# Six fields looked up by one-hot products, a ring of four pairs, and a third halved class

## What was changed

Fields 32 and 34 join the four looked-up fields, so 34 are gathered and the fifth gathered group has two fields instead of four. The three pairs of looked-up fields are spread over the 50 slots of two tiles, and their transposed values lie in a ring of four pairs. `hot_values` is done for every tile, for six fields, into the PSUM tile of the field transposes instead of that of the table products. The halved classes are 1, 3 and 5 instead of 1 and 4; all three use the second product buffer, which is half as large.

```diff
-HOT = (6, 23, 26, 30)
+HOT = (6, 23, 26, 30, 32, 34)
+HOT_ETS = PAIRS + 1
-HALVED = (1, 4)
+HALVED = (1, 3, 5)
...
-HOT_AT = [[-23 + 3 * k for k in range(PARTS)], [1 + 2 * k for k in range(PARTS)]]
-HOT_COPY_AT = [0, 16]
-HOT_FIRST = [[9 * p + k for k in range(PARTS)] for p in range(PAIRS)]
-HOT_FIRST_COPY_AT = [8, 17]
-HOT_FROM = [18, 19]
-HOT_V_AT = 18
-HOT_V_COPY_AT = [19, SLOTS + 1]
+HOT_AT = [[at + min(2 * k, 13) for k in range(PARTS)] for at in (-32, -17, 1)]
+HOT_COPY_AT = [-18, 0, 16]
+HOT_FIRST = [[at + k for k in range(PARTS)] for at in (-6, 2, 10)]
+HOT_FIRST_COPY_AT = [2, 10, 18]
+TABLE_AT = -8
+HOT_FROM = [17, 18, 19]
+HOT_V_AT, HOT_V_COPY_AT = 21, 22
...
-        et_hot = sb("et_hot", [P, HOTS, CHUNK])
+        et_hot = sb("et_hot", [P, HOT_ETS, 2, CHUNK])
-        prod = sb("prod", [P, 2, EMB, P])
+        prod = [sb("prod0", [P, EMB, P]), sb("prod1", [P, HALF, P])]
...
             def sources(t, g):
...
+                if g == B1 and t:
+                    pe.wait_ge(hot_v_ready, t)
...
             def hot_sources(c, p, k):
-                unit = PARTS * (2 * c + p) + k
+                unit = PARTS * (PAIRS * c + p) + k
                 if unit == 0:
                     pe.wait_ge(table_low, 1)
-                if k == 0 and p:
-                    pe.wait_ge(hot_copied, 2 * c + 1)
-                elif k == 0 and c:
-                    pe.wait_ge(hot_v_ready, 2 * c)
+                elif k == 0:
+                    pe.wait_ge(hot_copied, PAIRS * c + p)
...
-            def hot_values(c):
-                for p in range(PAIRS):
-                    pe.wait_ge(hot_in[p], 16 * (c + 1))
-                for h in range(2):
-                    for i in range(HOTS):
-                        last = mm(o_ps[:, 0, P * h + EMB * i:P * h + EMB * i + EMB],
-                                  et_hot[:, i, P * h:P * h + P].bitcast(F32R), pick_sb[:].bitcast(F32R),
-                                  start=h == 0 and i == 0, stop=True, skip_group_check=True)
+            def hot_values(t):
+                pe.wait_ge(e_copied, min(GROUPS * (t + 1) + 2, GROUPS * TILES))
+                for i in range(HOTS):
+                    last = mm(t_ps[:, 0:2, :].rearrange("p u x -> p (u x)")[:, EMB * i:EMB * i + EMB],
+                              hot_of(t, i), pick_sb[:].bitcast(F32R), start=i == 0, stop=True, skip_group_check=True)
                 last.then_inc(hot_v_done, 1)
+            def hot_of(t, i):
+                pair = PAIRS * (t // 2) + i // 2
+                return et_hot[:, pair % HOT_ETS, i % 2, P * (t % 2):P * (t % 2) + P].bitcast(F32R)
...
             def copy_hot(c, p):
-                act.wait_ge(hot_read, PARTS * (2 * c + p + 1))
-                if c:
-                    act.wait_ge(a_ready, PIECES * 2 * c)
-                copy(et_hot[0:64, 2 * p:2 * p + 2, :].bitcast(F32R), o_ps[0:64], ACT.Copy).then_inc(hot_copied, 1)
+                pair = PAIRS * c + p
+                act.wait_ge(hot_read, PARTS * (pair + 1))
+                if pair >= HOT_ETS:
+                    act.wait_ge(a_ready, PIECES * 2 * ((pair - HOT_ETS) // PAIRS + 1))
+                    act.wait_ge(hot_v_done, 2 * ((pair - HOT_ETS) // PAIRS + 1))
+                copy(et_hot[0:64, pair % HOT_ETS].bitcast(F32R), o_ps[0:64], ACT.Copy).then_inc(hot_copied, 1)
...
-                if n == -4:
+                if n == TABLE_AT:
```

More of the change, by code:

```diff
@@ L164, in hot_copies_at @@
     return out
-def chunk_at(n, at):
-    c, rest = divmod(n - at, 2 * SLOTS)
-    return c if rest == 0 and 0 <= c < CHUNKS else None
 def sums_at(n):
@@ L235, in build @@
         stage = [w1_flat[64 * (i % 2):64 * (i % 2) + 64, 1024 * (i // 2):1024 * (i // 2) + 1024] for i in range(STAGE)]
-        table_in = prod[0:PART, 1].rearrange("p e k -> p (e k)")[:, 0:HOTS * PARTS * EMB] \
+        table_in = prod[1][0:PART].rearrange("p e k -> p (e k)")[:, 0:HOTS * PARTS * EMB] \
             .rearrange("p (f k e) -> p f k e", f=HOTS, k=PARTS)
-        pick_in = prod[:, 1, EMB - 1, 0:EMB]
+        pick_in = prod[1][:, HALF - 1, 0:EMB]
         a_ps = psum("a_ps", [P, A_BANKS, 512])
@@ L267, in build @@
         hot_copied = sem("hot_copied")
-        hot_in = [sem(f"hot_in{p}") for p in range(PAIRS)]
+        hot_in = [sem(f"hot_in{i}") for i in range(HOT_ETS)]
         hot_v_done = sem("hot_v_done")
@@ L306, in hot_ids_of @@
             def hot_ids_of(c, p):
-                if 2 * c + p:
-                    sp.wait_ge(hot_distance, PARTS * (2 * c + p))
+                if PAIRS * c + p:
+                    sp.wait_ge(hot_distance, PARTS * (PAIRS * c + p))
                 sp.dma_start(hot_ids[0:PART], ids_hot[2 * p:2 * p + 2, CHUNK * c:CHUNK * c + CHUNK]
@@ L334, in hot_sources_of @@
             def hot_sources_of(c, p):
-                sp.wait_ge(hot_copied, 2 * c + p + 1)
-                sp.dma_start(et_hot[64:128, 2 * p:2 * p + 2, :], et_hot[0:64, 2 * p:2 * p + 2, :]).then_inc(hot_in[p], 16)
+                pair = PAIRS * c + p
+                n = pair % HOT_ETS
+                sp.wait_ge(hot_copied, pair + 1)
+                sp.dma_start(et_hot[64:128, n], et_hot[0:64, n]).then_inc(hot_in[n], 16)
             def dense_of(t):
@@ L360, in _ @@
                 for c, p, k in hot_at(n + 2):
-                    if k == PARTS - 1 and 2 * c + p + 1 < 2 * CHUNKS:
-                        hot_ids_of(c + p, 1 - p)
+                    if k == PARTS - 1 and PAIRS * c + p + 1 < PAIRS * CHUNKS:
+                        hot_ids_of(*divmod(PAIRS * c + p + 1, PAIRS))
                 for t, g in groups_at(n, COPY_AT):
@@ L447, in a_of @@
                         if HOT_FROM[p] == s and t % 2 == 0:
-                            pe.wait_ge(hot_in[p], 16 * (t // 2 + 1))
+                            pair = PAIRS * (t // 2) + p
+                            pe.wait_ge(hot_in[pair % HOT_ETS], 16 * (pair // HOT_ETS + 1))
                 halved = CLASS_OF[s] in HALVED
@@ L456, in a_of @@
                         if j < GATHERED:
-                            of = et[:, (GROUPS * t + j // GROUP) % ETS, j % GROUP, :]
+                            of = et[:, (GROUPS * t + j // GROUP) % ETS, j % GROUP, :].bitcast(F32R)
                         else:
-                            of = et_hot[:, j - GATHERED, P * (t % 2):P * (t % 2) + P]
-                        last = mm(a_ps[:, bank, column % 512:column % 512 + width], of.bitcast(F32R),
+                            of = hot_of(t, j - GATHERED)
+                        last = mm(a_ps[:, bank, column % 512:column % 512 + width], of,
                                   w_sb[:, at:at + width].bitcast(F32R), start=True, stop=True, skip_group_check=True)
@@ L474, in sums_of @@
                     else:
-                        of = prod[:, BUF_OF[k], e, 0:rows]
+                        of = prod[BUF_OF[k]][:, e, 0:rows]
                     last = mm(z_ps[0:rows, c % Z_BANKS, 0:P], of, id_sb[:], is_transpose=True,
@@ L526, in _ @@
                     hot_sources(c, p, k)
-                if (c := chunk_at(n, HOT_V_AT)) is not None:
-                    hot_values(c)
+                if (t := tile_at(n, HOT_V_AT)) is not None:
+                    hot_values(t)
                 for k in range(CLASSES):
@@ L577, in met_fields @@
                 if g == S1:
-                    last = copy(vt[:, :, at + SMALL:at + SMALL + 3], of[:, :, 0:3], ACT.Copy)
+                    last = copy(vt[:, :, at + SMALL:at + SMALL + size], of, ACT.Copy)
                 last.then_inc(v_ready, 1)
             def hot_distances(c, p, k):
-                unit = PARTS * (2 * c + p) + k
-                act.wait_ge(hot_ids_in, 16 * (2 * c + p + 1))
+                unit = PARTS * (PAIRS * c + p) + k
+                act.wait_ge(hot_ids_in, 16 * (PAIRS * c + p + 1))
                 if unit == 0:
@@ L598, in copy_hot @@
             def copy_hot(c, p):
-                act.wait_ge(hot_read, PARTS * (2 * c + p + 1))
-                if c:
-                    act.wait_ge(a_ready, PIECES * 2 * c)
-                copy(et_hot[0:64, 2 * p:2 * p + 2, :].bitcast(F32R), o_ps[0:64], ACT.Copy).then_inc(hot_copied, 1)
+                pair = PAIRS * c + p
+                act.wait_ge(hot_read, PARTS * (pair + 1))
[3 more added lines that the diff above has]
+                copy(et_hot[0:64, pair % HOT_ETS].bitcast(F32R), o_ps[0:64], ACT.Copy).then_inc(hot_copied, 1)
             def hot_met(t):
-                act.wait_ge(hot_v_done, t // 2 + 1)
+                act.wait_ge(hot_v_done, t + 1)
                 if t:
                     act.wait_ge(*products(t - 1, CLASSES - 1))
-                of = o_ps[:, 0, P * (t % 2):P * (t % 2) + P].rearrange("p (f e) -> p e f", f=HOTS)
-                copy(vt[:, :, V_S + SMALL - HOTS:V_S + SMALL], of, ACT.Copy).then_inc(hot_v_ready, 1)
+                of = t_ps[:, 0:2, :].rearrange("p u x -> p (u x)")[:, 0:EMB * HOTS].rearrange("p (f e) -> p e f", f=HOTS)
+                at = V_S + SMALL - HOTS
```

(15 more changed lines are left out.)

## What the kernel has to compute

```python
e = stack([tbl_f[ids[:, f]] for f in range(40)], axis=1)     # [2048, 40, 32]
I, J = np.triu_indices(40, k=1)                              # 780 pairs
z = einsum('bke,kef,bkf->bk', e[:, I], W, e[:, J])           # W [780, 32, 32]
h = concatenate([z, dense_ctx], axis=1)                      # [2048, 796]
h = maximum(h @ W_top1 + b_top1, 0)                          # 512
h = maximum(h @ W_top2 + b_top2, 0)                          # 256
y = h @ W_top3                                               # [2048, 1]
```

## Baseline

| | before |
|---|---|
| time, median of 3 runs | 820.96 us (820.59 to 821.35) |
| the profiled execution: its time, and its span | 822.8 us, 821.0 us |
| TensorE matmuls (PE), busy | 730.8 us, 89% |
| weight loads (PEld) | 685.3 us, 83% |
| VectorE (DVE) | 642.0 us, 78% |
| ScalarE (ACT) | 437.6 us, 53% |
| GpSimd (POOL) | 553.8 us, 67% |
| chain that ended last: PE, DVE, DMA | 72%, 7%, 5% |

### Its profile

One profiled execution on the slowest core, in us unless ns is written; L12 is line 12 of the kernel. 1 busy time (PEld: TensorE's weight loads), 2 busy tenths in 40 slices (PEclk: granted clock), 3 DMA queues, 4 the chain that ended last, 5 costly groups with the idle time before them and its releaser, 6 DMA issues.

```text
span 821.0 us, 15741 instructions
## 1 busy us (share of the span) xinstructions
PE 730.8 (89%) x5920; PEld 685.3 (83%) x5920; DVE 642.0 (78%) x1035; ACT 437.6 (53%) x907; POOL 553.8 (67%) x580
## 2 busy tenths in 40 slices
PE   0157899999998999899999999999999999989997
PEld 0046798889988998889989898898988899988987
DVE  3589878778886788788887888878887788877883
ACT  3798444745456455654556563663547455573311
POOL 6777777777777777776777767776777767772000
PEclk9999999999999999999999999999999999999999
DMA  8444312212122221321212221212112221221100
GB/s 182 137 127 130 81 40 47 58 41 53 34 53 46 53 55 22 72 44 47 47 40 58 46 54 28 62 43 56 40 41 64 40 51 34 52 49 43 26 8 1
DMA packets 68468, 45.33 MB, mean 55 GB/s; under 512 B 14022, under 2 KB 65514, under 8 KB 68266
## 3 DMA queue, kind: packets, MB, share of 16 engines
q1 hardware_dynamic: 49544, 34.78, 15.5%
q0 software_dynamic: 18432, 9.47, 8.0%
q10 hardware_dynamic: 418, 0.09, 0.1%
HBM read 23.31 MB, written 0.01 MB: 28 GB/s over the span
## 4 chain that ended last, share of the span: by engine, by line
PE 72%; DVE 7%; DMA 5%; ACT 4%; issue 3%; ACTq 0%; DVEq 0%
PE z_ps L476 30%; PE a_ps L460 21%; PE h_ps L493 9%; DMA hot_ids<-ids_hot_d 4%; PE t_ps L404 4%; PE h_ps L503 4%; PE o_ps L419 3%; DVE prod L745 3%; DVE prod L722 2%; DVE prod L734 2%; ACT hot L589 1%; PE h_ps L511 1%; PE o_ps L429 1%; ACT et_hot L602 1%; ACT vt L576 1%
## 5 line engine op out<-in xcount | busy, mean ns | idle before, releaser
L387 POOL DMA_INDIRECT raw<-tbl_d,ids_sb x576 | 553.6, 961 | 192.1 <-issue 169.1
L476 PE MATMUL z_ps<-id_sb,prod 128*128 128x128 f32 (+1 forms) x2560 | 344.6, 274 | 0.0
L460 PE MATMUL a_ps<-w_sb,et 128*128 128x256 f32 (+3 forms) x1152 | 299.5, 341 | 32.5 <-DVE prod L745 26.4
L476 PEld LDWEIGHTS z_ps<-id_sb,prod 128*128 128x128 f32 (+1 forms) x2560 | 292.8, 140 | 11.3
L460 PEld LDWEIGHTS a_ps<-w_sb,et 128*128 128x128 f32 x1152 | 178.7, 194 | 46.9 <-DVE prod L745 33.7
L734 DVE TENSOR_TENSOR prod<-a_ps,vt 128x512 f32<-128x512 f32 (+1 forms) x256 | 162.9, 654 | 64.0 <-PE a_ps L460 62.0
L722 DVE TENSOR_TENSOR prod<-a_ps,vt 128x512 f32<-128x512 f32 x256 | 168.8, 688 | 43.8 <-PE z_ps L476 31.6
L493 PE MATMUL h_ps<-zt,w_sb 128*128 128x128 f32 (+1 forms) x896 | 135.8, 275 | 0.0
L493 PEld LDWEIGHTS h_ps<-zt,w_sb 128*128 128x128 f32 (+1 forms) x896 | 121.8, 191 | 1.9
L716 DVE TENSOR_TENSOR prod<-a_ps,vt 128x512 f32<-128x512 f32 x128 | 88.1, 688 | 16.2 <-PE z_ps L476 9.7
L589 ACT ACTIVATE hot<-hot_ids,rows_sb 125x512 fp32r<-125x512 int32 x128 | 91.9, 718 | 14.8 <-DMA hot_ids<-ids_hot_d 13.8
(11 more groups left out here) (30 smaller groups left out, 426.3 us busy)
## 6 DMA issues: line engine op xcount, KB each, us to landing
et<-et SPq DMA_DIRECT2D x128, 128.0 KB
raw<-tbl_d,ids_sb POOLq DMA_INDIRECT x576, 2.3
w_sb<-w_d SPq DMA_DIRECT2D x40, 128.0 KB, 2.7
hot_ids<-ids_hot_d SPq DMA_DIRECT2D x16, 250.0 KB
et_hot<-et_hot SPq DMA_DIRECT2D x16, 128.0 KB
et<-et SPq DMA_DIRECT2D x32, 64.0 KB
w_sb<-w_top_d SPq DMA_DIRECT2D x1, 1792.0 KB
w_sb<-w_d SPq DMA_DIRECT2D x10, 112.0 KB, 3.5
```

The costliest lines, as they stand in the source:

```text
L387: pool.indirect_dma_start(out=raw[:, q % RAWS, i, :], out_offset=None, in_=tables[f], in_offset=bass.IndirectOffsetOnAxis(ap=ids_sb[:, t / ...
L460: last = mm(a_ps[:, bank, column % 512:column % 512 + width], of.bitcast(F32R), w_sb[:, at:at + width].bitcast(F32R), start=True, stop=Tru ...
L476: last = mm(z_ps[0:rows, c % Z_BANKS, 0:P], of, id_sb[:], is_transpose=True, start=e == 0, stop=e == count - 1, skip_group_check=True)
```

## Expected

Between start-up and tail it took the matmul engine (TensorE) to bound the kernel. From 820.96 us it took 11 us of net matmul work off and gave 6 us back: 816 us, range 806 to 829.

## On the chip

The edit cost 6.2% of the run time.

The changed kernel takes 872.61 us (median of 8 runs, 870.54 to 874.76), against 821.77 us (8 runs) for the kernel before: a ratio of 1.0615, with a 95% interval of 1.0598 to 1.0632. It is 50.8 us slower. The profiled execution has a span of 869.8 us, 48.8 more than before.

A forecast was written before the change was run, and what follows sets the result against it.

The forecast's parts named there:

- Matmul work falls by 11 us: TensorE's stream over 16 tiles: 27.9 us of transposes and 1.7 us removed, 15.4 and 3.2 us added, net 11 us less.
- Class 3 waits for VectorE by 0.6 us per tile: Halved class 3: four slots cost VectorE 7.6 us against 7.05 us on TensorE, so a wait of about 0.6 us.
- class 5 is hidden by other matmul work: Halved class 5 falls on slots with much other matmul work; no time of its own was given.
- 0.4 us per tile are given back in all: Halved classes and moved gathered groups together: 0.4 us per tile of the matmul saving lost again, 6 us in all.
- The third pair costs 16.9 us of matmul work: TensorE, third looked-up pair: 128 table products add 15.4 us, small value matmuls 3.2 us; dropped field transposes save 1.7 us.
- A longer start-up is balanced by a shorter tail: Both ends of the kernel: eight more one-hot units on a nearly full ScalarE, set against the shorter tail, no net time.
- The strongest way to slower: Third halved class waits like the others, 13 us for 16 passes; start-up 5 us longer; 828 us; slower overall 0.37.

## Review

### Why the prediction was wrong

It forecast 816 us, with a range up to 829, and the kernel takes 872.6. The main cause of the outcome is a place in ScalarE's list. Its copy of B1, the third of the five gathered groups, into the met fields (those that VectorE multiplies by) must wait until class 5 of the tile before is done. Halving class 5 moves that moment to the addition in slot 24, and ScalarE, which worked ahead until then, has 2.4 us of work (that copy and a one-hot unit) left when slot 0 begins. The copies behind it, two of which (`et_hot`, `zt`) TensorE needs in slot 1, come late. With the copy of B1 placed one slot later, and nothing else changed, the changed kernel took 844.8 us instead of 872.6, and the time between start-up and tail (from the start of tile 1 to that of tile 15) fell from 691.5 to 664.9 us, about that of the kernel before (664.0). The same move in the kernel before changed nothing (ratio 0.9993), so it was the change that made this place costly. That is 27.9 of the 50.8 us lost. The other large part is the start-up, 20.7 us.

Point by point:

- *Matmul work falls by 11 us (27.9 us of sums and 1.7 us of field transposes less, 18.6 us of table products and values more).* The counts are as said, and the sums that are left take 0.109 us each as before. But it was added up as if TensorE bounded every slot. In the halved classes it does not: in the changed kernel four of the eight slots of class 3 and class 5 take 1.9 to 2.0 us, the time of two products and an addition on VectorE, whatever TensorE has to do in them.
- *Class 3 waits for VectorE by 0.6 us per tile, class 5 is hidden by other matmul work, 0.4 us per tile are given back in all.* This term was mis-sized. Slots 12 to 16 (class 3) grew from 7.8 to 10.2 us, slots 21 to 24 (class 5) from 6.0 to 8.7 us, while slots 17 to 20, where class 4 is no longer halved, shrank by 3.0 us. The estimate compared four slots of VectorE with four of TensorE and left out the end of a halved class: the slot after its last one takes 2.8 us in slots 8 and 16 (8 and 20 before) and 2.3 us in slot 24, as the last addition stands behind the first product of the next class. With halving and the later copy together, and four looked-up fields, the kernel took 825.9 us against 822.4 with the later copy alone: of the 27.9 us that the 256 saved sums were to give, nothing is left.
- *The third pair costs 16.9 us of matmul work.* Between start-up and tail it cost nothing: from the start of tile 1 to that of tile 15 it is 664.9 us with six looked-up fields and 666.4 us with four, both with three halved classes and the later copy. TensorE's waits for the addition are 31.8 us with six and 41.6 us with four, so 9.8 us of the added matmuls may stand in time in which it would have waited; the rest was not isolated.
- *A longer start-up is balanced by a shorter tail.* This step failed outright. The start-up grew by 20.7 us, the tail by 0.5 us. Three pairs of one-hot units now stand at slots -6 to 17 without a gap, between the splits of the weights on ScalarE. Loading the ids once took 5.7 us off, cutting the work of eight units 4.1 us; halving alone adds 2.5 us. If these three add, which no run shows, some 8 us are left, and their cause stays open. The trace shows what stands there. The tables are now split at slot -8 instead of -4, and ScalarE waits 5.02 us for them, where it waited for none of them before (first row: before, second: after); no run put that split back. And TensorE waits for one-hot units ahead of slot 0.

```profile
35.40 1.04 ACT L644 ACTIVATE table<-prod 125x1024 fp32r<-125x1024 f32 x1
26.84 1.48 ACT L649 ACTIVATE table<-prod 125x1536 fp32r<-125x1536 f32 x1 [5.02 <-DMA prod<-tbl_d]
```

```profile
34.32 0.69 PE L417 MATMUL o_ps<-hot,table 125*64 125x256 f32 x2 [0.61 <-ACT hot L597]
36.67 0.69 PE L417 MATMUL o_ps<-hot,table 125*64 125x256 f32 x2 [1.66 <-ACT hot L597]
41.03 0.69 PE L417 MATMUL o_ps<-hot,table 125*64 125x256 f32 x2 [3.68 <-ACT hot L597]
43.82 0.69 PE L417 MATMUL o_ps<-hot,table 125*64 125x256 f32 x2 [2.10 <-ACT hot L597]
```

- *The strongest way to slower: the third halved class waits as the other two do, 13 us.* That size was about right: with halving and the later copy, TensorE waits 15.5 us longer for the addition than with the later copy alone (41.6 against 26.1 us). But it would have made 828 us with the start-up; the way in which the time really went, through ScalarE's list, was not among the ways considered.

What failed, then, is that the prediction followed TensorE and VectorE, and did not ask which other list waits for the event that the halving moves: between start-up and tail ScalarE, 53% busy on the page of the kernel before, had no term in the sum. The Trainium skill says in "PSUM — Partial Sum Buffer", section "Engine vs sequencer instructions", that ScalarE's, VectorE's and GpSimd's queues are strictly first in, first out. The trace agrees: the engine stood idle for 5.45 us with a one-hot unit behind the waiting copy that, in the run with the changed order, was done before ScalarE came to wait.

### What to carry to other kernels

When an operation is made to finish later, even off the critical path, look for every wait on that event in every engine's list, and then at what stands behind that wait: an engine with room in its average still blocks all of its later work. Where a list is static, put the work that another engine needs soon ahead of the copy that has slack; here one number in a table was worth 27.9 us. Ask, too, what the waiting work really needs: this copy needs the last product of class 5, but waits for the bank that only the addition frees; a wait for the product instead was not tried. And count a trade of TensorE's work against VectorE's slot by slot, with the end of each class, not as a sum over the kernel.

### What the runs showed of the hardware

Some waits of about 2 us cost more than their length, as TensorE's granted clock fell behind them. In slot 1 of the even tiles from 2 to 14 of the changed kernel TensorE waits 2.16 to 2.19 us for `et_hot`. Behind five of these seven waits (tiles 6 to 14) the clock fell from its higher level, 2.4 GHz, to the lower, 1.2 GHz, for part of the next 4 us; behind two (tiles 2 and 4) it did not. The 4 us from the end of the wait in tile 4 and in tile 6 (stretch, busy us of PE, PEld, DVE, ACT, POOL, granted clock, DMA share, GB/s):

```profile
273.50:277.50 4.00, 4.00 (x35) 3.82 (x36) 2.41 (x5) 3.94 (x8) 3.05 (x4) 1.00 0.53 111
...
370.90:374.90 4.00, 3.98 (x21) 3.98 (x22) 1.58 (x3) 3.46 (x7) 3.08 (x4) 0.57 0.53 115
```

TensorE counts as busy in both, but does 21 matmuls instead of 35. Slots 0 to 3 take 7.92 us in tile 4 (8.72 in tile 2, where a wait for `et` comes on top) and 9.38 us in each of the five tiles with a fall, so the lower clock costs about 1.5 us each time: some 7 of the 27.9 us, an estimate from these two numbers. With the copy of B1 one slot later the clock did not fall between tile 1 and tile 15. The Trainium skill says in "TensorE: Matmul & The Clock Gate", section "What's actually happening", that the throttled state is the default and that activity releases it; the five falls behind a wait agree with that, and the other two waits show that such a wait does not always bring one.

In the start-up of the changed kernel the granted clock was 0.62 to 0.70 in the three stretches of 10 us from 50 to 80 us, where the kernel before had 0.83 to 1.00. That it cost time there is not shown: with the copy of B1 one slot later it was 1.00, 1.00 and 0.66 in these stretches, and tile 1 began no earlier (121.2 against 120.8 us).
